# A second corner table with four-row blocks, gathered at once for the first two groups

**Profile.** The page is one execution under the profiler, slowest core; times in us unless marked ns, Lnnn a source line. Parts: engine busy times, 40 slices in busy tenths (PEclk is TensorE's granted clock), DMA queues, the critical chain, the costliest instruction groups (busy, mean ns, idle before and its releaser), DMA issues.

```text
span 2933.2 us, 69824 instructions
## 1 busy us (share of the span) xinstructions
PE 2308.8 (79%) x21314; PEld 1757.2 (60%) x21314; DVE 2023.3 (69%) x3571; ACT 891.6 (30%) x1404; POOL 1685.6 (57%) x1539
## 2 busy tenths in 40 slices
PE   3756597367969896989698969896989698969867
PEld 2433243266657666766676766676667566756746
DVE  6999606644777667766876786678667866696545
ACT  1323004201423332343233324332433243323122
POOL 0000002177767776777677767766777677756772
PEclk9877798677989998999899989998999899989978
DMA  5100120112121212221212221222222212311210
GB/s 113 43 29 29 33 72 0 57 46 49 48 88 46 53 47 91 48 53 45 92 49 51 54 85 46 52 67 65 50 51 81 63 48 52 92 44 41 48 48 18
DMA packets 81316, 160.19 MB, mean 55 GB/s; under 512 B 41663, under 2 KB 46189, under 8 KB 78685
## 3 DMA queue, kind: packets, MB, share of 16 engines
q0 software_dynamic: 49056, 99.65, 13.8%
q1 hardware_dynamic: 22592, 50.90, 4.9%
q10 hardware_dynamic: 9134, 3.81, 0.7%
HBM read 122.80 MB, written 31.46 MB: 53 GB/s over the span
## 4 chain that ended last, share of the span: by engine, by line
PE 56%; DVE 20%; issue 14%; ACT 3%; POOL 3%; POOLq 2%; DMA 1%; DVEq 1%; ACTq 0%; SPq 0%
PE psum L666 15%; PE psum L683 14%; PE psum L560 7%; PE psum L544 5%; PE psum L506 4%; PE psum L647 4%; POOL arena L421 3%; PE psum L531 2%; PE psum L569 2%; PE psum L532 1%; PE psum L525 1%; ACT arena L857 1%; POOLq L433 1%; ACT arena L852 1%; PE psum L636 1%
## 5 line engine op out<-in xcount | busy, mean ns | idle before, releaser
L421 POOL DMA_INDIRECT arena<-corner_table,arena x1519 | 1664.8, 1096 | 719.0 <-issue 569.9
L1342 DVE TENSOR_TENSOR arena<-arena 128x1152 f32<-128x1152 f32 x448 | 582.5, 1354 | 150.6 <-POOLq L406 108.8
L666 PE MATMUL psum<-ident,arena 128*128 128x128 f32 x4608 | 587.0, 283 | 75.8 <-DVE arena L1342 74.4
L683 PE MATMUL psum<-arena 128*128 128x128 f16 x9216 | 545.0, 222 | 61.6 <-issue 53.7
L666 PEld LDWEIGHTS psum<-ident,arena 128*128 128x128 f32 x4608 | 529.0, 147 | 97.8 <-issue 96.9
L683 PEld LDWEIGHTS psum<-arena 128*128 128x128 f16 x9216 | 537.5, 99 | 71.3 <-issue 70.7
L852 ACT ACTIVATE arena<-psum,biasT,w1scale 128x512 f32<-128x512 f32 x512 | 355.3, 781 | 41.5 <-PE psum L544 40.1
L896 ACT ACTIVATE arena<-psum 128x384 f16<-128x384 f32 x192 | 94.1, 490 | 869.9 <-PE psum L636 831.7
L394 POOL MEMSET arena<- 128x16128 f32 x1 | 13.6, 13552 | 477.1 <-DVE scaling L1397 477.1
L560 PE MATMUL psum<-arena,w 128*64 128x512 f32 x1024 | 248.0, 605 | 0.0
L1315 DVE TENSOR_SCALAR arena<-arena,pixel 128x1152 f16<-128x1152 f16 x512 | 225.4, 515 | 3.5 <-ACT arena L896 3.5
(11 more groups left out here) (225 smaller groups left out, 2863.9 us busy)
## 6 DMA issues: line engine op xcount, KB each, us to landing
corner_table<-arena SPq DMA_DIRECT2D x64, 448.0 KB
arena<-corner_table,arena POOLq DMA_INDIRECT x1519
arena<-c_dft SPq DMA_DIRECT2D x16, 1024.0 KB, 4.8
arena<-L_ffn_W ACTq DMA_DIRECT2D x4, 512.0 KB
out_dram<-X SPq DMA_DIRECT2D x8, 256.0 KB
w<-L_ffn_W ACTq DMA_DIRECT2D x2, 512.0 KB
arena<-c_taps SPq DMA_DIRECT2D x1, 392.0 KB
wout<-L_conv_out_w ACTq DMA_DIRECT2D x4, 64.0 KB
```

The costliest lines, as they stand in the source:

```text
L421: pool.indirect_dma_start(out=ring[:, slot, k, :], out_offset=None, in_=table_rows_of[parity], in_offset=bass.IndirectOffsetOnAxis(ap=ista ...
L666: mm = nc.tensor.matmul(P_TA[g // 4][:, g % 4 * P:(g % 4 + 1) * P], prod[:, slot, k, :], ident[:, :], start=(k == 0), stop=(k == K - 1), i ...
L683: mm = nc.tensor.matmul(P_PICK[p][:, k * P:(k + 1) * P], onehot[:, i, p * PCOLS + k * P:p * PCOLS + (k + 1) * P], tab16[:, part, g, i, :], ...
L1342: V.tensor_tensor(prod[:, slot].rearrange("p k (q c) -> p (k q) c", q=4), ring[:, place].rearrange("p k (q c) -> p (k q) c", q=4), weights ...
```

**Old kernel.**

| what | before |
|---|---|
| time, median of 3 runs | 2940.47 us (2939.86 to 2940.99) |
| the profiled execution's own time / its span | 2935.0 us / 2933.2 us |
| busy PE / DVE / ACT / POOL | 2308.8 / 2023.3 / 891.6 / 1685.6 us |
| chain that ended last, shares | PE 56%, DVE 20%, issue 14%, ACT 3%, POOL 3% |
| software DMA queue (gathers) | 49056 packets, 99.65 MB, 13.8% of 16 engines |
| first hardware DMA queue (tables among it) | 22592 packets, 50.90 MB, 4.9% of 16 engines |
| mean granted TensorE clock | 0.905 |

**Task.**

```python
def _L1_conv_ref(x, v_w, v_b, qd_w, ...):
    v = (x @ v_w + v_b).reshape(b_, h_, w_, G, C)          # G, C, K = 8, 32, 9
    deform = (x @ qd_w + qd_b).reshape(b_, h_, w_, G, K, 2)
    scale = (x @ qs_w).reshape(b_, h_, w_, G, K, 1) + dscale
    deform = (deform + prior) * jax.nn.sigmoid(scale) * MAX_SCALE
    weights = (x @ qw_w + qw_b).reshape(b_, h_, w_, G, K)
    out = _dcn_sample(v, deform, weights)   # bilinear: 4 corners at (home + deform), times weight, summed over K
    return out.reshape(b_, h_, w_, G * C) @ out_w + out_b
```

**Patch.** A second table in DRAM has a row for each base pixel and each of the two groups; it holds the corner rows of the pixel and of its neighbours at +1, +32 and +33. Each tile's values are written five times: once to the old table and, shifted, four times to the block table. VectorE tests whether every pixel's four corner taps are covered by the block of the first tap; if so for the whole tile, one gather of 2 KB a pixel fills four ring rows, otherwise the four single gathers run. Weights of all eight later taps, not of five, are moved to the ring row that holds their corners.

```diff
+BASES = N - SHIFTS[-1]
+TABLE_WRITES = 16 * 5
+IDX_COLS = GD * K + GA
-CONV_LINKS, GATE_LINKS, SUM_LINKS, PREP_LINKS, NORM_LINKS, MASK_LINKS = 16, 10, 4, 24, 17, 3
+CONV_LINKS, GATE_LINKS, SUM_LINKS, PREP_LINKS, NORM_LINKS, MASK_LINKS = 16, 10, 4, 30, 17, 3
...
                     sp.dma_start(tables[parity][i], vt[i % VT].rearrange("p g q c -> p (g q c)")).then_inc(p_tab[i % VT], 16)
+                    for r, shift in enumerate(SHIFTS):
+                        first, end = max(0, i * P - shift), min(BASES, (i + 1) * P - shift)
+                        sp.dma_start(block_tables[parity][first:end, :, r, :],
+                                     vt[i % VT][first + shift - i * P:end + shift - i * P, 0:GA].rearrange("p g q c -> p g (q c)")
+                                     ).then_inc(p_tab[i % VT], 16)
...
                             wait_alone(pool, g_free[slot], use + 1)
-                            always = KC if d < GA else 0
-                            for k in range(always):
-                                gather(k)
-                            if always:
-                                pool.reg_add(due[slot], due[slot], 16 * always)
                             at_word = (parity * T + 2 * i2 + s) * GD + d
                             word = pool.value_load(needed[0:1, bass.ds(at_word, 1)], min_val=0, max_val=2 ** K - 1)
-                            for first, last in ((KC, K),) if always else ((0, 3), (3, 6), (6, K)):
+                            if d < GA:
+                                with pool.If((word & 1) == 0):
+                                    n = GD * K + d
+                                    pool.indirect_dma_start(
+                                        out=ring[:, slot, 0:KC, :].rearrange("p k r -> p (k r)"), out_offset=None,
+                                        in_=block_rows_of[parity],
+                                        in_offset=bass.IndirectOffsetOnAxis(ap=istage[:, s, n:n + 1], axis=0),
+                                    ).then_inc(g_landed[slot], 16)
+                                    pool.reg_add(due[slot], due[slot], 16)
+                                with pool.If((word & 1) != 0):
+                                    for k in range(KC):
+                                        gather(k)
+                                    pool.reg_add(due[slot], due[slot], 16 * KC)
+                            for first, last in ((KC, K),) if d < GA else ((0, 3), (3, 6), (6, K)):
...
+                for a in range(GA):
+                    V.tensor_scalar(idx[:, slots, GD * K + a], u0[:, :, (GP + a) * K], float(GA), float(a), ALU.mult, ALU.add)
...
-                link(V.tensor_copy(idx[:, slots, :], dma_rows))
+                link(V.tensor_tensor(lead, spots[:, :, :, 0:1].broadcast_to([P, T, GA, KC]),
+                                     steps[:, :].unsqueeze(1).unsqueeze(1).broadcast_to([P, T, GA, KC]), ALU.add))
+                for j in range(KC):
+                    compared = V.tensor_tensor(same[j][:, :, :, 0:KC - 1], spots[:, :, :, 1:KC],
+                                               lead[:, :, :, j:j + 1].broadcast_to([P, T, GA, KC - 1]), ALU.is_equal)
+                link(V.tensor_tensor(apart, lead[:, :, :, 1:], spots[:, :, :, 1:KC], ALU.subtract))
+                for g in range(GA):
+                    found = V.tensor_reduce(out=regular[:, :, g], in_=same_all[:, :, :, g, 0:KC - 1], op=ALU.add, axis=AX.XY)
+                link(found)
+                link(V.tensor_scalar(regular, regular, KC - 1.5, None, ALU.is_gt))
+                V.tensor_scalar(astray, regular, -1.0, 1.0, ALU.mult, ALU.add)
+                link(V.tensor_tensor(apart, apart, regular.unsqueeze(3).broadcast_to([P, T, GA, KC - 1]), ALU.mult))
+                for j in range(KC):
+                    part = same[j][:, :, :, 0:KC - 1]
+                    kept = V.tensor_tensor(part, part, regular.unsqueeze(3).broadcast_to([P, T, GA, KC - 1]), ALU.mult)
+                link(V.tensor_tensor(spots[:, :, :, 1:KC], spots[:, :, :, 1:KC], apart, ALU.add))
+                for j in range(1, KC):
+                    own = same[j][:, :, :, j - 1]
+                    kept = V.tensor_tensor(own, own, astray, ALU.add)
+                V.tensor_copy(idx[:, slots, 0:GD * K], dma_rows)
...
                 for j in range(KC):
-                    shifted = V.tensor_tensor(moved[j], near[:, :, :, KC:K, :],
-                                              same[j].unsqueeze(4).broadcast_to([P, T, GA, KL, 4]), ALU.mult)
+                    shifted = V.tensor_tensor(moved[j], near[:, :, :, 1:K, :],
+                                              same[j].unsqueeze(4).broadcast_to([P, T, GA, K - 1, 4]), ALU.mult)
...
-                link(V.tensor_tensor(near[:, :, :, 0:KC, :], near[:, :, :, 0:KC, :], gain, ALU.add))
+                V.tensor_tensor(near[:, :, :, 1:KC, :], gain[:, :, :, 1:, :], gain[:, :, :, 1:, :], ALU.max)
+                link(V.tensor_tensor(near[:, :, :, 0, :], near[:, :, :, 0, :], gain[:, :, :, 0, :], ALU.add))
...
                 loose = cover_all[:, :, 0:GA * K].rearrange("p t (g k) -> p t g k", g=GA)[:, :, :, KC:K]
+                link(V.tensor_copy(cover_all[:, :, 0:GA * K].rearrange("p t (g k) -> p t g k", g=GA)[:, :, :, 0], astray))
                 V.tensor_tensor(loose, loose, rest, ALU.mult).then_inc(p_cov, 1)
```

More of the change, by code:

```diff
@@ L99, in constants @@
     parity = ROUND + (home[:, None, :] + (side[None, :, :] < 0)) % 2
+    steps = np.tile(GD * np.array(SHIFTS)[None, :], (P, 1))
     earlier = np.tile((np.arange(E)[None, :] < np.arange(E)[:, None]).reshape(1, E * E), (P, 1))
@@ L102, in constants, with build @@
     return {"c_dft": f(dft), "c_taps": f(taps), "c_grid": f(grid), "c_goff": f(goff), "c_earlier": f(earlier),
-            "c_parity": f(parity.reshape(P, 2 * K)), "c_ident": f(np.eye(P)), "c_pixel": f(pixel), "c_bits": f(2.0 ** np.arange(K)[None, :])}
-def build(nc, x, conv, ffns, dcn, const, tables, out):
+            "c_parity": f(parity.reshape(P, 2 * K)), "c_steps": f(steps), "c_ident": f(np.eye(P)), "c_pixel": f(pixel), "c_bits": f(2.0 ** np.arange(K)[None, :])}
+def build(nc, x, conv, ffns, dcn, const, tables, block_tables, out):
     ctx = ExitStack()
@@ L135, in build @@
         parity = sb("parity", [P, 2 * K])
+        steps = sb("steps", [P, KC])
         needed = sb("needed", [1, 2 * T * GD], I32)
@@ L209, in beside @@
                 f"p t ({' '.join(names)}) -> p t {' '.join(names)}", **{n: s for n, s in zip(names, shape)})
-        same = [beside(GA * KL * j, GA, KL) for j in range(KC)]
-        gain = beside(GA * KL * KC, GA, KC, 4)
-        moved = [beside(lo, GA, KL, 4) for lo in (144, 184, 224, 72)]
+        same = [beside(GA * (K - 1) * j, GA, K - 1) for j in range(KC)]
+        same_all = D[:, :, 0:GA * (K - 1) * KC].rearrange("p t (j g k) -> p t j g k", j=KC, g=GA)
+        gain = beside(64, GA, KC, 4)
+        lead, apart = beside(96, GA, KC), beside(104, GA, KC - 1)
+        spare = x0.rearrange("p t s l -> p t (s l)")
+        moved = [beside(lo, GA, K - 1, 4) for lo in (144, 208)] + \
+            [spare[:, :, lo:lo + 64].rearrange("p t (a b c) -> p t a b c", a=GA, b=K - 1) for lo in (0, 64)]
         rest = beside(130, GA, KL)
+        astray, regular = (D[:, :, lo:lo + GA] for lo in (140, 142))
         hat1, u1 = pos, sg
@@ L231, in build @@
         w4 = two(2 * T, S, 4)
-        idx = two(2 * T, GD * K, dt=U32)
-        istage = two(2, GD * K, dt=U32)
+        idx = two(2 * T, IDX_COLS, dt=U32)
+        istage = two(2, IDX_COLS, dt=U32)
         idx16 = two(2 * T, GP * K, dt=F16)
@@ L337, in build @@
         out_rows = out.rearrange("b (t r) w c -> (r w) b t c", t=T)
+        block_rows_of = [t.rearrange("n g r c -> (n g) (r c)") for t in block_tables]
         table_rows_of = [t.rearrange("n p (g r) -> (n p g) r", g=GD) for t in tables]
@@ L386, in _ @@
             for s in range(VT):
-                sp.wait_ge(p_tab[s], 16 * B * T // VT)
+                sp.wait_ge(p_tab[s], TABLE_WRITES * B * T // VT)
         @block.gpsimd
@@ L409, in gathers @@
                 for s in range(VT):
-                    wait_alone(pool, p_tab[s], 16 * (T // VT) * (b + 1))
+                    wait_alone(pool, p_tab[s], TABLE_WRITES * (T // VT) * (b + 1))
                 wait_alone(pool, p_mask, b + 1)
@@ L768, in _ @@
             act.dma_start(parity[:, :], const["c_parity"]).then_inc(ld_late, 16)
+            act.dma_start(steps[:, :], const["c_steps"]).then_inc(ld_late, 16)
             act.dma_start(earlier[:, :, :].rearrange("p a b -> p (a b)"), const["c_earlier"]).then_inc(ld_late, 16)
@@ L869, in samples @@
                     if i >= VT or not isinstance(b, int):
-                        act.wait_ge(p_tab[i % VT], 16 * (T // VT * b + i // VT))
+                        act.wait_ge(p_tab[i % VT], TABLE_WRITES * (T // VT * b + i // VT))
                     act.wait_ge(p_v, 2 * (T * b + i) + 1)
@@ L1074, in _ @@
             dve.wait_ge(ld_ws, 16 * 19)
```

(22 more changed lines are left out.)

**Predicted.** VectorE and TensorE were taken to set the pace in the middle of the kernel, with GpSimd ahead. 2940 - 75 (gathers) + 57 (VectorE) + 48 (block writes) = 2970 us, range 2905 to 3030 us.

**Effect.** Slower: a run takes 2.6% more time than it did.

| | before | after |
|---|---|---|
| time, median | 2940.16 us (4 runs) | 3017.11 us (4 runs, 3013.02 to 3017.65) |
| ratio to before, 95% interval | | 1.0265 [1.0249, 1.0282] |
| span of the profiled execution | 2933.2 us | 3011.3 us |
| busy PE / DVE / ACT / POOL | 2308.8 / 2023.3 / 891.6 / 1685.6 us | 2310.5 / 2063.8 / 888.6 / 1247.0 us |
| first hardware DMA queue | 22592 packets, 50.90 MB, 4.9% | 89696 packets, 83.38 MB, 8.5% |

The account below looks back on a forecast made before the run.

Parts of the forecast that it names:

- The place of the limit: Middle images: VectorE and TensorE set the pace, GpSimd runs ahead; cheaper gathers can return only 108.8 us, first and last image.
- The gain: First and last image: 75 of VectorE's 108.8 us of waiting for gathers come back; a stage's first gathers are still awaited.
- VectorE's new work: Preparation of each image, TensorE idle: more small operations and wider products and reductions, about 7 us an image, 57 us in all.
- the wide operations: Preparation of each image: three products and four reductions over eight taps in place of five, 1.6 times, 2.5 us more.
- The small operations: Preparation of each image: about 23 more small VectorE operations at 0.2 us each, 4.6 us.
- the price of the block writes: Preparation of each image: copies of tiles 4 to 7 wait for four 128 KB writes, 6 us an image, 48 us.
- The slower case that the forecast named: Block writes in each image's preparation: small pieces drain slowly, 12 us an image instead of 6, giving 3018 us.

**Why the prediction was wrong.**

The forecast had the right direction, but said 30 us where 77 us were measured. The main cause of the slowdown is the block writes, four more writes a tile that fill the second table: without them the kernel took 2920.2 us instead of 3017.1, so they cost 97 us.

- **The place of the limit held.** It was said that GpSimd is slack in the middle images, so that cheaper gathers can return at most the 108.8 us that VectorE waits for them, in the first and last image. With the block gathers alone the kernel took 2881.2 us against 2940.9: 27 us came back at each end of the profiled execution and nothing in the middle, where an image took 291.8 us against 290.2, though 424 us of GpSimd's busy time were gone (1685.6 to 1261.6 us).
- **The gain was put at 75 us and came to 60.** With the block gathers alone 55.6 of the 108.8 us of waiting stayed, and 49.3 in the whole change. In the two ends GpSimd still has to issue some 18 gathers a tile. The number 75 had nothing behind it but a guess at how many first gathers have to be waited for.
- **VectorE's new work was put at 57 us and came to 39.** The index stage, from the scaling of the positions to the last product of the preparation, grew by 5.1 us an image, not by 7. For the wide operations 2.5 us were said; they took 2.0. The forecast read three products off the chain where four run, and took both kinds to grow 1.6 times with the taps; the four products went from 492 to 686 ns each, 1.39 times, and the four reductions from 706 to 1022 ns, 1.45 times, so two errors nearly cancel. The small operations were too dear at 0.2 us each: 3.1 us are left for about 23 of them, 0.13 us each, as they overlap one another (four of 207 ns count as 0.6 us busy).
- **The step that failed is the price of the block writes: "I estimate 6 us more an image, 48 us in all".** They cost 97 us, 12 an image. The stage in which VectorE and ScalarE copy the tiles grew by 8.2 us in the first image and 13.0 us in each later one. The mechanism was the one named, copies of tiles 4 to 7 that wait for their buffers, but its size was guessed from a row of 4.75 us. That row is the time from the issue of one table write to its landing, not time in which the copies stood: in the kernel before, VectorE waited 2.5 us for table writes in all eight images together and ScalarE 3.9 us. Two things make up the 97 us.
- **First, drain.** Before, a tile had 448 KB to write; now it has 960 KB. In the first image, with no gathers running, the DMA engines moved 293 GB/s at a 90% busy share, which makes 3.4 us for a tile's 960 KB (983,040 bytes), where the copies want one buffer every 1.5 us. With four buffers, the last copy must wait for four tiles' writes. With all writes at 128 rows, where only this is left, the kernel took 2982.5 us, 62 us above the one without writes. Pieces of 1 KB instead of 512 bytes took back 11 us of that. The other 51 us were not divided further between the bytes, what the 1 KB pieces still cost, and the gathers that run beside the writes. The trace shows that the gathers have a part: with all writes at 128 rows the copy stage was 3.4 us longer in the first image than without block writes, but 7.9 us in the later ones. There the gathers took 22.7% of the engines' time, the writes 76.1% instead of 90.4%, and a tile's writes started every 3.90 us instead of 3.26. The forecast had no term for that. The Trainium skill, in "Perfetto Trace Analysis", section "DMA Optimizations", says that small DMAs, under 2 KB, have a significant overhead per transfer. A block write here is 128 KB in all, and only its pieces are small; that small pieces cost time is what this trace shows, with 4.10 MB against 5.09 MB moved in 14 us.
- **Second, writes with an odd row count.** The first tile's block write shifted by one pixel has 127 rows. Once the writes before it had drained, 6.6% of the 16 DMA engines' time was busy, about one engine's worth, at 18 GB/s, and SyncE stood 4.7 to 7.3 us at the issue behind it, in each of the eight images. With the table padded so that each write has 128 rows, the kernel took 2982.5 us instead of 3017.1, 35 us less, and no issue of a block write took over 1.92 us. That run also padded the writes of 95 and 96 rows, so the 35 us belong to the clipped writes together. The forecast did not look at the row counts, although the diff shows them in `first` and `end`. The Trainium skill, in "DMA: Bandwidth & Descriptors", section "Why a DMA increments its semaphore by 16 and not by 1", states that a transfer is spread over the largest number of engines up to 16 that divides its outermost dimension, and gives one engine for 127 partitions. The trace agrees: one engine's worth of work while the write runs, and 128 rows cure it.
- **The slower case that the forecast named, 3018 us, was met in part by luck.** It took 12 us an image for the block writes "if the small pieces drain slowly", and 12 were measured. But 35 of the 97 us were row counts, and halving the number of pieces gave back only 11. The total fits besides because the gathers returned 15 us less than forecast and VectorE's work cost 18 us less.

The pieces add up to 2940 - 60 (gathers) + 39 (VectorE) + 62 (drain) + 35 (clipped writes) = 3016 us. Each is the difference of one run to the next, so they must add up; how the gain and the costs would come out in another order was not measured. The independent support is the copy stage, which shrank by 4.7 us in the first image and 4.5 us in the later ones with the padding, 36 us in all, and by 3.4 and 7.9 us more without block writes, 59 us in all. That the drain acts through the four copy buffers is read from the waits: VectorE's copies waited 119.5 us for block writes, and 9.8 us for writes of the old table where there were no block writes. A kernel with more buffers was not tried.

**What to carry to other kernels.**

Price extra traffic in the stage that issues it: bytes over the rate that this stage shows, against the pace at which its buffers are refilled, and count what else uses the engines there. A queue that is 8.5% busy over the whole span can have the engines 90% busy in the 23 us that count. A row of the chain that is a DMA's landing time is not a price of waiting; look up what the engines waited. Look at the row count of each shifted or clipped DMA at an edge; here padding to 128 rows rather than clipping gave 35 us. And work taken from an engine that runs ahead is paid only where it does not, here the two ends.

**What was not expected of the hardware.**

- One write of 127 rows, 127 KB, left the DMA engines 6.6% busy, about one engine of 16, and blocked the next issue for 4.6 us or more, while the other block writes of the first image were issued in 0.5 to 0.9 us each.
- Indirect gathers of 2 KB a partition took GpSimd 1195 ns on average, those of 512 bytes 1063 ns: four times the bytes for 1.12 times the time. With the block gathers alone it was 1309 against 1066 ns.
- Issue on SyncE was slower where the engines were nearly full: the four block writes of a tile between the first and the last took 2.5 to 2.8 us to issue in the first image, and 2.6 to 3.5 us in the fourth, where gathers ran beside them; with 1 KB pieces 2.1 to 2.4 us in the first image.
